# The ends of two graph attention layers, cut into blocks for ScalarE and VectorE, and a bias moved into the node product

## Chip, cores, metric

The kernel runs on one core of a Trainium2 chip. The metric is the device time of one execution in microseconds (us), the median of several runs. TensorE (PE in the profile, its weight loads PEld) multiplies matrices, VectorE (DVE) and ScalarE (ACT) work element by element on 128 partitions, GpSimd (POOL) here only issues gathers by index, SyncE (SP) issues plain transfers. The engines run on their own and are ordered by semaphores alone.

## What is computed

Four graph layers on 6250 nodes of 128 features and 100000 edges, each added to its input and followed by a layer norm. The change is in the second one, two attention layers (GAT) whose sum with the input is then normalised:

```python
h = x @ W_node + b_node
for l in range(2):
    g = h @ lyr_W[l]
    s = (g * att_src[l]).sum(-1);  d = (g * att_dst[l]).sum(-1)
    e = leaky_relu(s[src] + d[dst], 0.2)          # every edge, and a self loop for every node
    ex = exp(e - segment_max(e, dst)[dst])
    alpha = ex / segment_sum(ex, dst)[dst]
    h = segment_sum(g[src] * alpha[:, None], dst) + lyr_bias[l]
x = layernorm(x + h)
```

## The kernel before

**Layout.** The nodes lie in 49 blocks (NB) of 128 partitions, so a node array is a tile of 128 x 6272: `x` (x_rows), `gx` (gat_g, 131 columns a block: g, a column of ones, s, d) and `acc` (130 columns a block). GROUPS are 13 groups of four blocks, the last with one.

**Stages.** Every stage is one `Block`: each engine has its own list of instructions in it, and the next stage starts when all engines are through. For each of the two layers there are three stages, all in `gat_layer`:

1. `gat_nodes`. SP loads the weights (`loads`), PE transposes the rows, VectorE and ScalarE take turns in copying the transposed groups out of PSUM (L413, L420), PE multiplies by the weight (L832), VectorE adds `base` (L868) and SP stores the table for the gathers. VectorE computes the two attention columns of the weight at L857, after it has waited for all loads (L848, ahead of L849). In layer 0 the node projection W_node and its bias are folded into the weight and into `base`: `bn`, a column spread to 128x128, times `wx` (L823), added at L863.
2. `gat_edges`. 832 tiles of 128 edges in 16 chunks of 52. GpSimd gathers the rows by index (L917) into a ring of two chunks; for each chunk VectorE makes the spread tiles (L1001), computes weights from the transposed scores (`weights`, from the copy at L1008 on), rescales one block of `acc`, and in `sums` builds a selector for four tiles at a time (L1078) and adds PE's products to `acc` (L1089). ScalarE multiplies the gathered rows by their weights (L984).
3. The end of the layer, in `gat_layer` itself (L1125 to L1155). VectorE merges the self loop: small instructions over 128x49 up to `w_loop` (L1138) and `w_sum` (L1139), with one Exp on ScalarE (L1153). Then g3 = g3 * w_loop, acc = acc * w_sum, g3 = g3 + acc, g3 = g3 + bias, each one instruction over 128x6272 (L1140 to L1143). In layer 1 it adds `x` (L1147) and normalises with `norm_vector` and `norm_scalar`: a sum over features (L443), the mean taken off in four parts (L448), the square on ScalarE in four parts (L469), a sum of each (L452), the root on ScalarE (L471), reciprocal (L456) and the multiplication (L458).

**RowNorm** (L589 to L648), which the change calls and which the kernel already uses at the end of the first layer and of the program, works in halves (seven and six groups): `measure_vector` issues one statistics instruction (bn_stats, L606) a block, `vary_vector` one aggregate (bn_aggr, L611) a block and adds the epsilon (L613), `root_scalar` takes the root (L618), `scale_vector` makes reciprocal and shift (L623, L625); `normalise_scalar` handles groups 0 to 8 on ScalarE (L636), `normalise_vector` groups 9 to 12 on VectorE (L644). The end of the program issues it in this order, which the change takes over:

```python
for q in range(2):
    for g in norm.groups(q):
        ...                                  # add x into group g
        norm.measure_vector(e, g)
        if q and g == norm.groups(1)[1]:
            norm.scale_vector(e, 0)
    norm.vary_vector(e, q)
norm.scale_vector(e, 1)
norm.normalise_vector(e, self.val)
```

Of the kernel before, what the change touches and what calls it, by code (L numbers as in the profile page):

```python
# [10 lines left out]
ALU = mybir.AluOpType  # L11
# [774 lines left out]
def gat_nodes(k, c, w, layer, x, gx, node, d_parts, bias, table):  # L786
    name = f"gat{layer}"
    g3, xw = blocks3(gx, GROW), GROW if layer else F
    with ExitStack() as pre:
# [8 lines left out]
                 (bias[:, :], broadcast_row(w["L1_gnn_lyr_bias"][layer]))]  # L798
        if layer == 0:
            loads += [(wn[:, :], w["L1_gnn_W_node"]), (bn[:, 0:1], w["L1_gnn_b_node"].unsqueeze(1))]  # L800
# [4 lines left out]
        with k.nc.Block() as block:  # L805
# [10 lines left out]
            def _(e):  # L816
# [4 lines left out]
                e.wait_ge(*widened.at(1))  # L821
                if layer == 0:
                    e.matmul(k.psum[5][:, 0:GROW], bn[:, :], wx[:, :], start=True, stop=True)  # L823
                    e.matmul(k.psum[4][:, P:P + GROW], wn[:, :], wx[:, :], start=True, stop=True).then_inc(*folded.up())
                    e.wait_ge(*whole_in.at(1))
# [15 lines left out]
            def _(e):  # L841
# [7 lines left out]
                e.memset(wx[:, F:F + 1], 0.0).then_inc(*dve.up())  # L849
                if layer == 0:  # L850
                    e.tensor_copy(whole[:, 0:P], bn[:, 0:1].to_broadcast([P, P])).then_inc(*dve.up())
                    e.wait_ge(*wn_turned.at(1))
                    then(e.tensor_copy(wn[:, :], k.psum[4][:, 0:P]))
                    e.tensor_copy(bn[:, :], whole[:, 0:P]).then_inc(*dve.up())
# [5 lines left out]
                cols_vector(e, k, cols, turned, out_v)  # L860
                if layer == 0:
                    e.wait_ge(*folded.at(1))
                    e.tensor_tensor(base[:, :], base[:, :], k.psum[5][:, 0:GROW], ALU.add).then_inc(*dve.up())  # L863
                    e.tensor_copy(whole[:, :], k.psum[4][:, P:P + GROW]).then_inc(*whole_in.up())
# [15 lines left out]
def gat_edges(k, c, ed, name, acc, table, local_rows, d_parts):  # L880
    with ExitStack() as mid:
# [28 lines left out]
        with k.nc.Block() as block:  # L910
# [77 lines left out]
            def _(e):  # L988
# [107 lines left out]
                for cn in range(CHUNKS):  # L1096
# [3 lines left out]
                    sums(cn)  # L1100


def gat_layer(k, c, ed, w, layer, gx, x, acc, table, local_rows):
    name = f"gat{layer}"
    with ExitStack() as own:
        node, bias = k.sb(name + "_node", 8 * NB, ctx=own), k.sb(name + "_bias", F, ctx=own)
        d_parts = k.sb(name + "_d_parts", 3 * NB, BF16, ctx=own)
        stat = k.sb("ln1_stat", 3 * NB, ctx=own)
        gat_nodes(k, c, w, layer, gx if layer else x, gx, node, d_parts, bias, table)
        gat_edges(k, c, ed, name, acc, table, local_rows, d_parts)  # L1110
        acc3, nd = blocks3(acc, ROW), lambda j: node[:, j * NB:(j + 1) * NB]
        g3 = blocks3(gx, GROW)[:, :, 0:F]
        s, d = (blocks3(gx, GROW)[:, :, F + j] for j in (1, 2))
        has, loop, high, w_loop, w_sum, total = (nd(j) for j in range(2, 8))
        dve, compared, exped = k.begin("dve", "compared", "exped")
        norm = k.begin(*NORM)
        with k.nc.Block() as block:
            @block.vector
            def _(e):
# [19 lines left out]
                then(e.tensor_tensor(w_sum, w_sum, total, ALU.mult))  # L1139
                e.tensor_tensor(g3, g3, over(w_loop, F), ALU.mult).then_inc(*dve.up())  # L1140
# [1357 lines left out]
```

## Time and profile before

| | us |
|---|---|
| median of three runs | 8394.66 (8384.22 to 8396.07) |
| profiled execution | 8392.62 |
| its span, first to last instruction | 8390.8 |
| VectorE busy | 5152.7 (61%) |
| ScalarE busy | 1894.2 (23%) |
| GpSimd busy | 5677.4 (68%) |
| TensorE busy | 4942.6 (59%) |

Shares over the whole span are averages over stages with different limits; no engine is busy all the time. The trace gives every instruction with start, length, the idle time of its engine before it and what ended that idle time. Where rows of several instructions are merged, the length is from the first start to the last end, and xN is their count.

### The profile page before, as it was taken

Reading aid. Unit: us, or ns where it says so; the run is one execution under the profiler, and the core shown is the slowest. Engines: PE = TensorE matmul, PEld = TensorE weight load, DVE = VectorE, ACT = ScalarE, POOL = GpSimd, SP = SyncE. Lnnn points to the kernel's source line nnn. Section 1 sums busy time; section 2 is a strip of 40 time slices with the busy share of each in tenths; the row PEclk is TensorE's granted clock in tenths of the full one; section 3 lists DMA queues with packets and bytes.
Section 4 is the critical chain, followed back from the end, with each engine's and each line's share of the span. In section 5 each row is a group of like instructions: output and inputs, shape, how many; then the busy total and the mean of one; then the engine's idle time right before and its main releaser. Section 6 shows DMA issues by size and latency. Waiting matters only on the chain. (4 is left out here: it accounts for less than half of the span.)

```text
span 8390.8 us, 93373 instructions
## 1 busy us (share of the span) xinstructions
PE 4942.6 (59%) x23551; PEld 3198.0 (38%) x23667; DVE 5152.7 (61%) x19559; ACT 1894.2 (23%) x4819; POOL 5677.4 (68%) x5712
## 2 busy tenths in 40 slices
PE   3443443333323343299898889898778888443443
PEld 3333323333323333244333333333277777433333
DVE  4333354444444444676898888888887887633334
ACT  0000032222202222110223232323354545400001
POOL 7777717777647777311777777777767777377775
PEclk8555566666666666699999999999899999755555
DMA  2111112222222222187787888787767777111111
GB/s 73 52 51 51 48 43 77 77 77 77 66 69 77 77 77 76 39 324 312 253 252 246 249 247 247 244 247 242 212 190 211 211 212 211 36 51 51 52 52 51
DMA packets 434050, 1155.57 MB, mean 138 GB/s; under 512 B 105892, under 2 KB 147332, under 8 KB 420600
## 3 DMA queue, kind: packets, MB, share of 16 engines
q0 software_dynamic: 295984, 849.83, 34.8%
q1 hardware_dynamic: 123068, 275.14, 9.7%
q10 hardware_dynamic: 14476, 24.62, 0.9%
q8 instruction: 207, 3.39, 0.2%
q14 instruction: 315, 2.58, 0.1%
HBM read 1016.65 MB, written 132.52 MB: 137 GB/s over the span
## 5 line engine op out<-in xcount | busy, mean ns | idle before, releaser
L917 POOL DMA_INDIRECT gat_ring<-gat_table,psrc_idx x1664 | 1635.7, 983 | 789.9 <-issue 490.9
L576 DVE TENSOR_TENSOR acc<-acc,bank 128x129 f32 (+1 forms) x1664 | 480.3, 289 | 1253.8 <-PE bank L544 1208.9
L1843 POOL DMA_INDIRECT pair<-right_table,idx_r_idx x782 | 793.5, 1015 | 349.4 <-issue 207.0
L1994 POOL DMA_INDIRECT msg<-left_table,pidx_idx x832 | 806.5, 969 | 280.3 <-issue 235.0
L514 POOL DMA_INDIRECT gcn_sum_ring<-gcn_table,src_idx x782 | 775.8, 992 | 277.0 <-issue 237.7
L1843 POOL DMA_INDIRECT acc<-left_table,idx_l_idx x782 | 790.1, 1010 | 238.4 <-issue 203.6
L514 POOL DMA_INDIRECT gin_sum_ring<-in_x,src_idx x782 | 769.6, 984 | 250.6 <-issue 237.1
L1882 PE MATMUL bank<-pair,ident 128*128 128x512 f32 x1564 | 833.7, 615 | 71.6 <-DMA pair<-right_table,idx_r_idx 70.5
L1905 ACT ACTIVATE positive<-acc 128x512 f32<-128x512 f32 x782 | 492.5, 630 | 1566.9 <-DVE acc L1933 1566.9
L544 PE MATMUL bank<-gcn_sum_ring,gcn_sum_hot 128*128 x1664 | 420.1, 432 | 624.0 <-DMA gcn_sum_ring<-gcn_table,src_idx 613.4
L544 PE MATMUL bank<-gin_sum_ring,gin_sum_hot 128*128 x1664 | 403.0, 417 | 557.3 <-DMA gin_sum_ring<-in_x,src_idx 520.0
L1945 DVE CUSTOM_DVE_ANT_0 positive<-positive,bank 128x128 f32<-128x128 f32 x3128 | 702.2, 276 | 1.1 <-issue 0.2
L970 PE MATMUL bank<-gat_ring,gat_hot 128*128 128x130 f32 x3328 | 536.5, 312 | 269.4 <-DVE gat_hot L1078 269.3
L1879 PE MATMUL bank<-edge_w,feat 128*128 128x512 bf16 x2254 | 642.6, 392 | 40.8 <-DVE acc L1933 17.9
L544 PEld LDWEIGHTS bank<-gcn_sum_ring,gcn_sum_hot 128*128 128x128 f32 x1664 | 361.4, 320 | 682.8 <-issue 682.8
L1933 DVE TENSOR_TENSOR acc<-acc,bank 128x512 f32<-128x512 f32 x782 | 530.8, 679 | 129.3 <-PE bank L1882 127.1
L970 PEld LDWEIGHTS bank<-gat_ring,gat_hot 128*128 128x128 f32 x3328 | 461.7, 215 | 340.8 <-DVE gat_hot L1078 282.2
L544 PEld LDWEIGHTS bank<-gin_sum_ring,gin_sum_hot 128*128 128x128 f32 x1664 | 346.3, 308 | 614.2 <-issue 614.2
L1089 DVE TENSOR_TENSOR acc<-acc,bank 128x130 f32 x1664 | 480.4, 289 | 107.6 <-PE bank L970 63.5
L1008 DVE COPY gat_turned<-bank 52x256 f32<-52x256 f32 x32 | 13.3, 417 | 800.8 <-PE bank L947 800.8
L984 ACT ACTIVATE gat_ring<-gat_ring,gat_wt 128x129 f32<-128x129 f32 x1664 | 491.2, 389 | 1.0
L940 PE MATMUL bank<-gat_d_parts,gat_spread 128*128 x1664 | 207.0, 183 | 404.8 <-issue 202.2
(544 smaller groups left out, 9189.8 us busy)
## 6 DMA issues: line engine op xcount, KB each, us to landing
gat_place<-local_rows SPq DMA_DIRECT2D x128, 416.0 KB, 3.9
left_table<-rel_out SPq DMA_DIRECT2D x49, 1032.0 KB, 4.8
right_table<-rel_out SPq DMA_DIRECT2D x49, 1032.0 KB, 3.9
feat<-attr_rows SPq DMA_DIRECT2D x194, 256.0 KB, 5.8
gat_ring<-gat_table,psrc_idx POOLq DMA_INDIRECT x1664
types<-type_rows SPq DMA_DIRECT2D x98, 256.0 KB, 4.5
msg<-left_table,pidx_idx POOLq DMA_INDIRECT x832
gin_sum_ring<-in_x,src_idx POOLq DMA_INDIRECT x782, 2.5
```

Of the source, the lines that this page charges most:

```text
L514: e.indirect_dma_start(ring[:, at:at + F], None, table[:, :], bass.IndirectOffsetOnAxis(ap=ed["src"][:, i:i + 1], axis=0)).then_inc(*got[b ...
L544: m = e.matmul(sums(b, n), hot[b % NH][:, n * P:(n + 1) * P], ring[:, bass.ds(at[(b * Q + n) % BATCH], width)], start=True, stop=True)
L917: e.indirect_dma_start(ring[:, at:at + TROW], None, table[:, :], bass.IndirectOffsetOnAxis(ap=ed["psrc"][:, i:i + 1], axis=0)).then_inc(*g ...
L970: m = e.matmul(sums_of(q, n), hot[q % NH][:, n * P:(n + 1) * P], ring[:, at:at + TROW], start=True, stop=True)
L984: m = e.mul(row, row, wt[:, i % CT:i % CT + 1])
L1843: e.indirect_dma_start(to[j % NG][:, n * LROW:(n + 1) * LROW], None, tab[:, :], bass.IndirectOffsetOnAxis(ap=idx[:, i:i + 1], axis=0)).the ...
L1879: e.matmul(x, m, edge_w[:, q * LROW:q * LROW + HC], start=(q == 0), stop=False)
L1882: e.matmul(x, c["ident"][:, :], side(rights, i), start=False, stop=True).then_inc(*edge_made.up())
L1905: e.activation(positive[i % NA][:, :], side(lefts, i), ACT.Relu, scale=0.8).then_inc(*relued.up())
L1933: e.tensor_tensor(xs, xs, k.psum[bank_x[i % NX]][:, 0:HC], ALU.add).then_inc(*summed.up())
L1945: d = e.tensor_tensor_reduce(out=pos[:, s], in0=pos[:, s], in1=k.psum[bank_a[at % NE]][:, s], scale=1.0, scalar=0.0, op0=ALU.mult, op1=ALU ...
L1994: e.indirect_dma_start(rows[j % NG][:, n * LROW:(n + 1) * LROW], None, left[:, :], bass.IndirectOffsetOnAxis(ap=ed["pidx"][:, i:i + 1], ax ...
```

## The change

- In the end of both layers ScalarE multiplies `acc` by `w_sum`, one block an instruction, and counts up once a group (`scaled`). VectorE follows by group: one fused instruction a block, g3 * w_loop + acc. The three wide instructions and the add of the bias are gone.
- In layer 1 VectorE adds each group to `x` (128x512), issues the statistics instructions for it, and the rest of the norm is RowNorm on `x`, in place, with `scale_vector` of the first half behind the second group of the second half.
- The bias of layer 0 is not added at its end; it is folded into `base` in the nodes of layer 1, by the path that layer 0 has for `b_node`: a column load, two copies, a product on PE, an add. The broadcast load of the bias is left out in layer 0.
- The bias of layer 1 is added to `x` in the edge part of layer 1: one instruction for group cn behind the sums of chunk cn, for the chunks 0 to 12 (`shift`).

```diff
@@ -795,9 +795,8 @@
         tv = table[:, :].rearrange("(b p) f -> b p f", p=P)
         loads = [(wx[:, 0:F], w["L1_gnn_lyr_W"][layer]), (att[:, 0:F], broadcast_row(w["L1_gnn_att_src"][layer])),
                  (att[:, F:2 * F], broadcast_row(w["L1_gnn_att_dst"][layer])),
-                 (bias[:, :], broadcast_row(w["L1_gnn_lyr_bias"][layer]))]
-        if layer == 0:
-            loads += [(wn[:, :], w["L1_gnn_W_node"]), (bn[:, 0:1], w["L1_gnn_b_node"].unsqueeze(1))]
+                 (bn[:, 0:1], (w["L1_gnn_lyr_bias"][0] if layer else w["L1_gnn_b_node"]).unsqueeze(1))]
+        loads.append((bias[:, :], broadcast_row(w["L1_gnn_lyr_bias"][1])) if layer else (wn[:, :], w["L1_gnn_W_node"]))
         weight = wx if layer else whole
         loaded, turned, out_v, out_s, product, taken = k.begin("loaded", "turned", "out_v", "out_s", "product", "taken")
         dve, wn_turned, widened, folded, whole_in, stored = k.begin(
@@ -819,9 +818,11 @@
                     e.transpose(k.psum[4][:, 0:P], wn[:, :], c["ident"][:, :]).then_inc(*wn_turned.up())
                 cols_tensor(e, k, c, x, turned, out_v, out_s, xw)
                 e.wait_ge(*widened.at(1))
+                m = e.matmul(k.psum[5][:, 0:GROW], bn[:, :], wx[:, :], start=True, stop=True)
                 if layer == 0:
-                    e.matmul(k.psum[5][:, 0:GROW], bn[:, :], wx[:, :], start=True, stop=True)
-                    e.matmul(k.psum[4][:, P:P + GROW], wn[:, :], wx[:, :], start=True, stop=True).then_inc(*folded.up())
+                    m = e.matmul(k.psum[4][:, P:P + GROW], wn[:, :], wx[:, :], start=True, stop=True)
+                m.then_inc(*folded.up())
+                if layer == 0:
                     e.wait_ge(*whole_in.at(1))
                 e.wait_ge(*out_v.at(EVEN))
                 e.wait_ge(*out_s.at(ODD))
@@ -847,20 +848,20 @@
                 e.memset(base[:, F:F + 1], 1.0).then_inc(*dve.up())
                 e.wait_ge(*loaded.at(len(loads), 16))
                 e.memset(wx[:, F:F + 1], 0.0).then_inc(*dve.up())
+                then(e.tensor_copy(whole[:, 0:P], bn[:, 0:1].to_broadcast([P, P])))
                 if layer == 0:
-                    e.tensor_copy(whole[:, 0:P], bn[:, 0:1].to_broadcast([P, P])).then_inc(*dve.up())
                     e.wait_ge(*wn_turned.at(1))
-                    then(e.tensor_copy(wn[:, :], k.psum[4][:, 0:P]))
-                    e.tensor_copy(bn[:, :], whole[:, 0:P]).then_inc(*dve.up())
+                    e.tensor_copy(wn[:, :], k.psum[4][:, 0:P]).then_inc(*dve.up())
+                e.tensor_copy(bn[:, :], whole[:, 0:P]).then_inc(*dve.up())
                 for j in range(2):
                     e.wait_ge(*dve.now())
                     e.tensor_tensor_reduce(out=scratch[:, :], in0=wx[:, 0:F], in1=att[:, j * F:(j + 1) * F], scale=1.0,
                                            scalar=0.0, op0=ALU.mult, op1=ALU.add,
                                            accum_out=wx[:, F + 1 + j:F + 2 + j]).then_inc(*(widened if j else dve).up())
                 cols_vector(e, k, cols, turned, out_v)
+                e.wait_ge(*folded.at(1))
+                e.tensor_tensor(base[:, :], base[:, :], k.psum[5][:, 0:GROW], ALU.add).then_inc(*dve.up())
                 if layer == 0:
-                    e.wait_ge(*folded.at(1))
-                    e.tensor_tensor(base[:, :], base[:, :], k.psum[5][:, 0:GROW], ALU.add).then_inc(*dve.up())
                     e.tensor_copy(whole[:, :], k.psum[4][:, P:P + GROW]).then_inc(*whole_in.up())
                 e.wait_ge(*dve.now())
                 for j, (lo, hi) in enumerate(THREES):
@@ -877,7 +878,7 @@
 
 
 
-def gat_edges(k, c, ed, name, acc, table, local_rows, d_parts):
+def gat_edges(k, c, ed, name, acc, table, local_rows, d_parts, shift=None):
     with ExitStack() as mid:
         sb = lambda n, w, dt=F32, rows=P: k.sb(f"{name}_{n}", w, dt, rows, mid)
         NH, NP2, U = 3, 3, CT // GR
@@ -1098,6 +1099,11 @@
                     weights(cn)
                     rescale(cn)
                     sums(cn)
+                    if shift and cn < len(GROUPS):
+                        x, bias = shift
+                        lo, hi = GROUPS[cn]
+                        e.tensor_tensor(blocks3(x)[:, lo:hi, :], blocks3(x)[:, lo:hi, :],
+                                        bias[:, :].unsqueeze(1).to_broadcast([P, hi - lo, F]), ALU.add).then_inc(*zeroed.up())
 
 
 def gat_layer(k, c, ed, w, layer, gx, x, acc, table, local_rows):
@@ -1105,15 +1111,16 @@
     with ExitStack() as own:
         node, bias = k.sb(name + "_node", 8 * NB, ctx=own), k.sb(name + "_bias", F, ctx=own)
         d_parts = k.sb(name + "_d_parts", 3 * NB, BF16, ctx=own)
-        stat = k.sb("ln1_stat", 3 * NB, ctx=own)
         gat_nodes(k, c, w, layer, gx if layer else x, gx, node, d_parts, bias, table)
-        gat_edges(k, c, ed, name, acc, table, local_rows, d_parts)
+
+        gat_edges(k, c, ed, name, acc, table, local_rows, d_parts, (x, bias) if layer else None)
         acc3, nd = blocks3(acc, ROW), lambda j: node[:, j * NB:(j + 1) * NB]
-        g3 = blocks3(gx, GROW)[:, :, 0:F]
+        g3, x3 = blocks3(gx, GROW)[:, :, 0:F], blocks3(x)
         s, d = (blocks3(gx, GROW)[:, :, F + j] for j in (1, 2))
         has, loop, high, w_loop, w_sum, total = (nd(j) for j in range(2, 8))
-        dve, compared, exped = k.begin("dve", "compared", "exped")
-        norm = k.begin(*NORM)
+        compared, exped, scaled, summed, mixed = k.begin("compared", "exped", "scaled", "summed", "mixed")
+        norm = RowNorm(k, "ln1", x, own)
+        dve = norm.dve
         with k.nc.Block() as block:
             @block.vector
             def _(e):
@@ -1136,23 +1143,48 @@
                 then(e.tensor_tensor(total, total, w_loop, ALU.add))
                 then(e.reciprocal(total, total))
                 e.tensor_tensor(w_loop, w_loop, total, ALU.mult).then_inc(*dve.up())
-                then(e.tensor_tensor(w_sum, w_sum, total, ALU.mult))
-                e.tensor_tensor(g3, g3, over(w_loop, F), ALU.mult).then_inc(*dve.up())
-                then(e.tensor_tensor(acc3[:, :, 0:F], acc3[:, :, 0:F], over(w_sum, F), ALU.mult))
-                then(e.tensor_tensor(g3, g3, acc3[:, :, 0:F], ALU.add))
-                e.tensor_tensor(g3, g3, bias[:, :].unsqueeze(1).to_broadcast([P, NB, F]), ALU.add
-                                ).then_inc(*dve.up())
-                if layer == 1:
-                    e.wait_ge(*dve.now())
-                    e.tensor_tensor(g3, g3, blocks3(x), ALU.add).then_inc(*dve.up())
-                    norm_vector(e, stat, g3, blocks3(x), dve, *norm)
+                e.tensor_tensor(w_sum, w_sum, total, ALU.mult).then_inc(*mixed.up())
+                e.wait_ge(*dve.now())
+
+                def whole(g):
+                    lo, hi = GROUPS[g]
+                    e.wait_ge(*scaled.at(g + 1))
+                    for b in range(lo, hi):
+                        m = e.scalar_tensor_tensor(out=g3[:, b, :], in0=g3[:, b, :], scalar=w_loop[:, b:b + 1],
+                                                   in1=acc3[:, b, 0:F], op0=ALU.mult, op1=ALU.add)
+                    m.then_inc(*summed.up())
+
+                if layer == 0:
+                    for g in range(len(GROUPS)):
+                        whole(g)
+                else:
+                    for q in range(2):
+                        for g in norm.groups(q):
+                            lo, hi = GROUPS[g]
+                            whole(g)
+                            e.wait_ge(*summed.now())
+                            e.tensor_tensor(x3[:, lo:hi, :], x3[:, lo:hi, :], g3[:, lo:hi, :], ALU.add).then_inc(*dve.up())
+                            e.wait_ge(*dve.now())
+                            norm.measure_vector(e, g)
+                            if q and g == norm.groups(1)[1]:
+                                norm.scale_vector(e, 0)
+                        norm.vary_vector(e, q)
+                    norm.scale_vector(e, 1)
+                    norm.normalise_vector(e, x)
 
             @block.scalar
             def _(e):
                 e.wait_ge(*compared.at(2))
                 e.activation(node[:, 5 * NB:7 * NB], node[:, 5 * NB:7 * NB], ACT.Exp).then_inc(*exped.up())
+                e.wait_ge(*mixed.at(1))
+                for lo, hi in GROUPS:
+                    for b in range(lo, hi):
+                        m = e.mul(acc3[:, b, 0:F], acc3[:, b, 0:F], w_sum[:, b:b + 1])
+                    m.then_inc(*scaled.up())
                 if layer == 1:
-                    norm_scalar(e, stat, g3, blocks3(x), *norm)
+                    for q in range(2):
+                        norm.root_scalar(e, q)
+                        norm.normalise_scalar(e, q, x)
 
 
 def split_vector(e, x, rest, part, dve, done):
```

## Rows read from the trace of the kernel before

**Rows 1.** by stretches: length, busy PE PEld DVE ACT POOL (instructions), clock, DMA
```profile
2319.36:2350.30 30.94, 0.00 (x0) 0.00 (x0) 30.06 (x19) 0.28 (x1) 0.00 (x0) 0.53 0.00 0
...
2381.00:3499.70 1118.70, 415.91 (x2736) 344.59 (x2736) 516.62 (x1683) 251.00 (x864) 817.94 (x832) 0.65 0.28 75
3499.70:3565.80 66.10, 0.00 (x0) 0.00 (x0) 64.65 (x33) 7.86 (x7) 0.00 (x0) 0.52 0.00 0
```

**Rows 2.** timeline, end of layer 0: start, length, engine, line, operation, tiles, count
```profile
2323.27 0.20 DVE L1139 TENSOR_TENSOR gat_node<-gat_node 128x49 f32<-128x49 f32 x1
...
2343.56 6.69 DVE L1143 TENSOR_TENSOR gat_g<-gat_g,gat_bias 128x6272 f32<-128x6272 f32 x1
```

**Rows 3.** timeline, end of layer 1.
```profile
3503.65 0.20 DVE L1139 TENSOR_TENSOR gat_node<-gat_node 128x49 f32<-128x49 f32 x1
...
3552.88 1.28 ACT L471 ACT_TABLE_LOAD   x1
...
3559.04 6.69 DVE L458 TENSOR_TENSOR x_rows<-gat_g,ln_stat 128x6272 f32<-128x6272 f32 x1
```

**Rows 4.** timeline, edge part of layer 0: ScalarE's multiply by a column
```profile
1689.65 13.27 ACT L984 ACTIVATE gat_ring<-gat_ring,gat_wt 128x129 f32<-128x129 f32 x45
```

**Rows 5.** VectorE's fused instruction at L2384: its line (min/median/max ns), then the timeline
```profile
L2384 DVE SCALAR_TENSOR_TENSOR acc<-gcn_bias,gcn_dinv,gcn_h x49: 337/339/381, 7312.2 to 7324.9; 128x128 f32<-128x128 f32 x49
...
7312.24 12.99 DVE L2384 SCALAR_TENSOR_TENSOR acc<-gcn_bias,gcn_dinv,gcn_h 128x128 f32<-128x128 f32 x49 [3.66 <-PEq L2152]
```

**Rows 6.** timeline, end of the program (RowNorm)
```profile
8353.35 0.68 DVE L2403 TENSOR_TENSOR end_val<-end_val,x_rows 128x512 f32<-128x512 f32 x1
...
8354.07 0.87 DVE L606 BATCH_NORM_STATS2 end_raw<-end_val 128x6 f32<-128x128 f32 x4
8354.86 0.68 DVE L2403 TENSOR_TENSOR end_val<-end_val,x_rows 128x512 f32<-128x512 f32 x1
...
8363.96 1.95 DVE L611 BATCH_NORM_AGGREGATE end_mv<-end_raw 128x2 f32<-128x6 f32 x28
8365.95 0.18 DVE L613 TENSOR_SCALAR end_mv<-end_mv 128x28 f32<-128x28 f32 x1
...
8369.05 0.31 DVE L623 RECIPROCAL end_rstd<-end_root 128x28 f32<-128x28 f32 x1
...
8369.61 10.87 ACT L636 ACTIVATE end_val<-end_val,end_shift,end_rstd 128x128 f32<-128x128 f32 x28 [3.22 <-DVE end_shift L625]
...
8374.64 1.50 DVE L611 BATCH_NORM_AGGREGATE end_mv<-end_raw 128x2 f32<-128x6 f32 x21
...
8380.39 0.21 ACT L618 ACTIVATE end_root<-end_mv 128x21 f32<-128x21 f32 x1
...
8381.18 3.42 DVE L644 TENSOR_SCALAR end_val<-end_val,end_rstd,end_shift 128x128 f32<-128x128 f32 x13
```

**Rows 7.** timeline, nodes of layer 0, then layer 1; brackets: idle time before
```profile
1171.44 0.43 SPq L809 DMA_DIRECT2D gat_bn<-in_L_gnn_b_node  x1
1174.91 0.22 DVE L851 COPY gat_whole<-gat_bn 128x128 f32<-128x128 f32 x1 [5.34 <-issue]
...
2352.99 0.43 SPq L809 DMA_DIRECT2D gat_bias<-in_L_gnn_lyr_bias  x1
2355.98 0.06 DVE L849 MEMSET gat_w<- 128x1 f32 x1 [5.06 <-DMA gat_bias<-in_L_gnn_lyr_bias]
...
2367.74 10.74 DVE L868 TENSOR_TENSOR gat_g<-bank,gat_base 128x393 f32<-128x393 f32 x17 [1.12 <-PE bank L832]
```

**Rows 8.** edge part of layer 1: groups (busy, mean ns, idle), then L917 (min/median/max ns)
```profile
L917 POOL DMA_INDIRECT gat_ring<-gat_table,psrc_idx x832 | 817.9, 983 | 362.4 <-issue 244.1 <-POOLq L805 109.1 <-PE bank L970 9.1
...
L1008 DVE COPY gat_turned<-bank 52x256 f32<-52x256 f32 x16 | 6.7, 416 | 400.4 <-PE bank L947 400.4
...
L917 POOL DMA_INDIRECT gat_ring<-gat_table,psrc_idx x832: 938/944/1462, 2389.1 to 3459.3; - x167
```


## The prediction

> **What bounds the kernel now.** One core runs the stages one after another, each closed by a barrier of all engines, so what a stage loses or saves reaches the end in full unless an engine of the same stage covers it. I read three views in this order: the table by stretches, to see who works in the stages that the change touches; the timeline of the two layer ends, for the order; and the groups by line of the second layer's edge part, because the change puts new VectorE work there.
>
> In the table by stretches [rows 1] the end of layer 0 lasts 30.94 us with VectorE busy for 30.06 and ScalarE for 0.28; the end of layer 1 lasts 66.10 with VectorE at 64.65 and ScalarE at 7.86; TensorE and GpSimd do nothing in either. These two stretches are a chain on one engine. The edge part between them (1118.70 us) is another matter: VectorE is busy for 516.62 us, GpSimd for 817.94. There GpSimd's gathers set the pace. From the first to the last of them their idle time is 244.1 us of the constant 0.30 between two issues, and only 9.1 us are put down to a wait for TensorE's products; the 109.1 us lie before the first gather [rows 8].
>
> The profiled execution took 8392.62 us (span 8390.8), 2.0 below the median of the three runs, 8394.66. I make the sum on the trace and take it off the median.
>
> **The end of layer 0.** From the end of L1139 (2323.27 + 0.20 = 2323.47) to the end of L1143 (2343.56 + 6.69 = 2350.25) there are 26.78 us: four passes of 6.69 over 128x6272 [rows 2]. The change leaves one pass on VectorE, block by block (a fused multiply and add), and one on ScalarE; the pass of the bias goes elsewhere.
> ScalarE's multiply of 128x129 by a column, 45 in a row, took 13.27 us, 0.295 each [rows 4]; 49 take 14.45. VectorE's fused instruction of the same shape and operands, 49 in a row, took 12.99 us: each lasts 0.339, but they overlap, one every (12.99 - 0.339)/48 = 0.264 [rows 5]. A group of four is then 1.18 us on ScalarE and 3 x 0.264 + 0.339 = 1.13 on VectorE. So ScalarE sets the pace, VectorE follows a group behind, and what is left after ScalarE's last block is about 1.1 us. End: 0.03 + 14.45 + 1.1 = 15.6 us. Gain 26.8 - 15.6 = 11.2; I take 11.1.
> The ScalarE page of the Trainium skill ("ScalarE: Activation LUTs", Rules for kernel authors) would keep a plain mul on VectorE, since that engine is faster per element. By that advice the pass would stay there, nearly two passes of 0.26 a block in a row, and layer 0 would win about 1 us instead of 11. The row speaks for ScalarE here because it is idle, not because it is quick.
>
> **The end of layer 1.** From the end of L1139 (3503.85) to the end of L458 (3559.04 + 6.69 = 3565.73) there are 61.88 us, nine passes' worth [rows 3]. The new order is, but for the fused instructions, that of the end of the program, which the trace shows [rows 6]. A group there is an add over 512 columns (0.68, the statistics begin 0.72 after it) and four statistics instructions (0.87, the next add begins 0.79 after them): 1.51 us. Four fused instructions and one hand-over come to it: 1.13 + 0.04, so 2.68 us. ScalarE's 1.18 stays ahead; VectorE is the bound. Counted from 3503.85:
> - first group of ScalarE done, VectorE starts: 1.3
> - seven groups, 18.8: 20.1; 28 aggregates 1.95 and the epsilon 0.18 with hand-overs: 22.4
> - two groups, 5.4, on from 22.3: 27.7; reciprocal and shift 0.56: 28.2, and ScalarE starts its 28 normalising instructions, 10.87 us, done at 39.1
> - VectorE meanwhile: three groups 8.0, last block about 1.0, 21 aggregates 1.50, epsilon: 38.9
> - second root behind ScalarE's last at 39.0; from that root to the end of VectorE's 13 normalising instructions the end of the program took 8381.18 + 3.42 - 8380.39 = 4.2: 43.2.
> Gain 61.9 - 43.2 = 18.7. The table load ahead of the root, 1.28 us [rows 3], falls between ScalarE's last multiply (about 14.5) and the variance (22.4), so it costs nothing; without that gap it would cost its 1.28.
> The bound from above for the new instructions: no overlap, one every 0.339. Then layer 1 loses 49 x 0.075 = 3.6 and layer 0, now led by VectorE, 2.3. From below: as quick as a statistics instruction, 0.87/4 = 0.22, worth 2.2 in layer 1 and nothing in layer 0, where ScalarE leads. I take 0.264, measured on the same operation.
>
> **The bias of layer 0 goes into the nodes of layer 1.** One more load stands ahead of the last one on SP's queue; an issue takes 0.43, and VectorE waits for the last landing ([rows 7]: bias issued at 2352.99, the wait ends at 2355.98). That is 0.45 on the path. Then two copies of 128x128 (0.22 each) ahead of the reductions at L857, with hand-overs 0.45: both delay the first copy out of PSUM, for which TensorE waits. The product with the bias queues on TensorE behind the last transposes, and VectorE's add of it falls into the 1.12 us that VectorE waits for the first product [rows 7]; free, and at most about 0.3 without that cover. Sum +0.9. The nodes of layer 0 lose a load: 0.45 earlier, up to 0.95 if the small column, which took 1174.91 - 1171.87 = 3.04 from the end of its issue, is what landed last; the row of layer 1 says 2.56 for a broadcast. I take -0.6. Net +0.3, between -0.5 and +1.0.
>
> **The bias of layer 1 goes into the edge part.** Thirteen adds (twelve of 128x512 at 0.68 and one short) stand behind the sums of the chunks 0 to 12, ahead of the next chunk's spread tiles on VectorE. Queued behind them: the spread tiles, SP's place loads and TensorE's small products that follow from them. All that ends before VectorE's copy at L1008, in front of which it idles 400.4 us in 16 chunks, 25 each [rows 8]: 0.68 does not show there. What can show is GpSimd, since each delay of a gather moves the end. A gather takes 944 ns in the median, 938 at least, 983 in the mean, 1462 at most [rows 8]. The 0.039 over the median times 832 is 32 us; put on the 13 selector builds and 4 spread tiles of 16 chunks (272 instructions of VectorE from SBUF), that is 0.12 us each. Thirteen more give +1.5; the bounds are 0 and 13 x 0.52 = 6.8. A gain is excluded, it only adds work.
>
> **Sum.** -11.1 - 18.7 + 0.3 + 1.5 = -28.0. The execution of the trace would take 8364.6, the median 8366.7.
>
> **The rivals.**
> - *Small tiles do not overlap* (beside ScalarE's writes into the same tile): 0.339 each, 5.9 us back: 8372.6. Against it: 12.99 us for 49 [rows 5].
> - *GpSimd stands still for each shift*: the whole 0.68 is lost, 8.5 in place of 1.5: 8373.7. For it: gathers of up to 1462 ns exist. Against: the mean. The SBUF page of the Trainium skill ("SBUF — State Buffer", Who interferes with whom) has this rule: a VectorE instruction with two SBUF inputs and a GpSimd instruction that reads SBUF lock each other out, and the second waits for the first to finish. The trace agrees that there is an effect, with 0.12 us on average.
> - *The change does not do what it says*: ScalarE's multiplies and VectorE's work run one after the other. Layer 0 then takes 14.45 + 12.9 = 27.4, no gain, layer 1 loses 13.2 of its 18.7: total -5.5 + 1.8 = -3.7, 8391.0. Against it: the count goes up by group, and in the end of the program ScalarE normalises while VectorE measures [rows 6].
> - *Slower*: one mechanism, the shift in the edge part. GpSimd is the bound there, so a shift that held it for over 29.5/13 = 2.3 us each, say because gathers queue up behind it, would eat all. At 3 us: 39 against 29.5, 8404. The longest gather is 0.52 over the shortest, so this is far off.
>
> **How the numbers follow.** Forecast 0.76, no overlap 0.07, GpSimd still 0.07, one after the other 0.06, slower 0.04. About 0.2% (16.8 us) is what a measurement of this kernel can tell from no change; the first three lie beyond it, the fourth within. So faster 0.90, same 0.06, slower 0.04. Range: above, the bounds of both the fused instruction and the shifts, 8366.7 + 5.9 + 7.0 = 8379.6; below, -2.2 and -1.5 and -0.8 for the bounds, and some 5 because the three runs spread over 11.9 us: 8357. It leaves out the last two rivals.
>
> **What would show it.** The end of layer 0 about 15.6 us from L1139's successor, with ScalarE's 49 multiplies near 14.5 us without gaps and VectorE in groups behind it; the end of layer 1 about 43 us, VectorE without waits until the second root; the load of the root's table inside ScalarE's idle time; the gathers' mean near 985 ns; the wait at L849 (layer 1) some 0.45 later. Wrong would be: gaps between the fused instructions, a gather mean above 990, VectorE waiting for `scaled` in layer 1, or the waits at L1008 gone.

## The result, and the profile after

The median is 8359.44 us (8355.51 to 8366.98) beside 8395.36 for the kernel before in the same runs. The two medians lie 35.9 us apart; the ratio on record, with its interval, is 0.9964 [0.9954, 0.9973], which is 30.2 us faster (22.7 to 38.6). The forecast for the median was 8366.7: the measured one lies 7.3 below it, near the lower end of the range (8357). The profiled execution took 8364.58 us, its span 8362.8, 28.0 less than the one before. The forecast for it was 8364.6.

Two windows of the kernel after first, each cut at the points that the prediction used: from the end of `w_sum` (the product at L1139, now L1146) to the end of the last instruction of that layer's end. The columns are length, then busy time and instructions of TensorE, its weight loads, VectorE, ScalarE and GpSimd, the granted clock, the DMA share and GB/s.

```profile
2321.89:2337.49 15.60, 0.00 (x0) 0.00 (x0) 13.90 (x50) 14.41 (x49) 0.00 (x0) 0.50 0.00 0
3490.09:3533.37 43.28, 0.00 (x0) 0.00 (x0) 40.36 (x180) 30.11 (x88) 0.00 (x0) 0.50 0.00 0
```

Where layer 0's end had 26.78 us of VectorE alone [rows 2], both engines are now busy for 14 of 15.6 us. Layer 1's end went from 61.88 [rows 3] to 43.28, with VectorE the bound (40.36 busy). The timeline of layer 0's end in the kernel after (start, length, engine, line, operation, tiles, count, idle time before):

```profile
2321.69 0.20 DVE L1146 TENSOR_TENSOR gat_node<-gat_node 128x49 f32<-128x49 f32 x1
2321.93 14.41 ACT L1182 ACTIVATE acc<-acc,gat_node 128x128 f32<-128x128 f32 x49 [1.42 <-DVE gat_node L1146]
2323.32 14.17 DVE L1153 SCALAR_TENSOR_TENSOR gat_g<-gat_g,gat_node,acc 128x128 f32<-128x128 f32 x49 [1.43 <-ACT acc L1182]
2337.76 0.33 SPq L808 DMA_DIRECT2D gat_w<-in_L_gnn_lyr_W  x1
```

ScalarE runs without a gap, 0.294 a block; VectorE begins a group behind it and is held to its pace (14.17 for 49, where 12.99 were possible, [rows 5]). The same view of layer 1's end, the first group, the turn between the halves and the close:

```profile
3490.13 14.42 ACT L1182 ACTIVATE acc<-acc,gat_node 128x128 f32<-128x128 f32 x49 [1.42 <-DVE gat_node L1146]
3491.52 1.14 DVE L1153 SCALAR_TENSOR_TENSOR gat_g<-gat_g,gat_node,acc 128x128 f32<-128x128 f32 x4 [1.43 <-ACT acc L1182]
3492.69 0.69 DVE L1166 TENSOR_TENSOR x_rows<-x_rows,gat_g 128x512 f32<-128x512 f32 x1
3493.42 0.87 DVE L606 BATCH_NORM_STATS2 ln_raw<-x_rows 128x6 f32<-128x128 f32 x4
3494.21 1.13 DVE L1153 SCALAR_TENSOR_TENSOR gat_g<-gat_g,gat_node,acc 128x128 f32<-128x128 f32 x4
...
3504.56 1.28 ACT L618 ACT_TABLE_LOAD   x1
...
3510.38 1.95 DVE L611 BATCH_NORM_AGGREGATE ln_mv<-ln_raw 128x2 f32<-128x6 f32 x28
...
3518.39 10.88 ACT L636 ACTIVATE x_rows<-x_rows,ln_shift,ln_rstd 128x128 f32<-128x128 f32 x28 [5.58 <-DVE ln_shift L625]
...
3529.17 0.21 ACT L618 ACTIVATE ln_root<-ln_mv 128x21 f32<-128x21 f32 x1
...
3529.95 3.42 DVE L644 TENSOR_SCALAR x_rows<-x_rows,ln_rstd,ln_shift 128x128 f32<-128x128 f32 x13
```

A group comes every 2.69 us (3491.52 to 3494.21), the table load lies in ScalarE's idle time, and VectorE hardly waits.

The other stages changed by small amounts of both signs. The table gives stage lengths in us, each from the first instruction of a stage to that of the next in the timelines (first load of the nodes, first gather, first instruction of an end); "nodes" include the wait up to the first gather. The three columns on the right are traces of the experiments below. Those ran on three chips, on which the kernel before takes 8413 to 8417 us; "after again" is from one of them, its two neighbours from another. The relation edges are the edge part of a later layer, from its first gather to the first of its second pass over the edges.

| stage | before | after | before again | after again | both biases at the ends |
|---|---|---|---|---|---|
| nodes, layer 0 | 39.82 | 38.21 | 41.90 | 40.55 | 41.72 |
| end, layer 0 | 31.16 | 19.99 | 31.16 | 19.98 | 27.82 |
| nodes, layer 1 | 38.58 | 38.18 | 40.40 | 41.02 | 39.26 |
| gathers of layer 1, first to last | 1070.24 | 1069.67 | 1069.32 | 1071.56 | 1071.56 |
| end, layer 1 | 66.27 | 47.68 | 66.26 | 47.65 | 56.63 |
| relation edges | 2076.51 | 2082.08 | 2068.64 | 2071.04 | 2076.57 |

The ends repeat to 0.03 us. The relation edges, which the change does not touch, took between 2068.6 and 2082.1 over all the traces of this study, so the 5.6 us that they took more in the first pair says nothing of the change. Whole spans are thus less certain than the ends: the first pair differs by 28.0 us, the second by 22.9 (8401.5 to 8378.6). The medians of the timed runs differ by 35.9 and 32.8, and no trace tells what makes up the rest.

### The profile page after: what moved, and what is told of

Same layout as the page of the kernel before. It is cut to its first block and busy times, and to the rows that moved or that the text cites. A ratio compares the mean times of both kernels' runs of the same rounds, so it can differ in the third digit from the quotient of the medians.

```text
span 8362.8 us, 93733 instructions
## 1 busy us (share of the span) xinstructions
PE 4940.9 (59%) x23553; PEld 3194.0 (38%) x23669; DVE 5131.4 (61%) x19781; ACT 1930.3 (23%) x4950; POOL 5680.4 (68%) x5712
## 5 line engine op out<-in xcount | busy, mean ns | idle before, releaser
L1911 PE MATMUL bank<-edge_w,feat 128*128 128x512 bf16 x2254 | 642.1, 392 | 41.9 <-DVE acc L1965 19.1
L1009 DVE COPY gat_turned<-bank 52x256 f32<-52x256 f32 x32 | 13.3, 417 | 792.2 <-PE bank L948 792.2
```

The source lines that it names most:

```text
L1911: e.matmul(x, m, edge_w[:, q * LROW:q * LROW + HC], start=(q == 0), stop=False)
```

## The experiments

Each kernel was timed beside the kernel before on the same chip. The diffs stand against the change and are cut to the lines that matter, with three dots for what is left out. Where a text says that a stage is so much longer, it is set against the change's second trace.

**The change again.**

> The change itself, unaltered, for a closer time and as a second profile of it on the chip of the three runs beside it. By the sum of my steps 28.0 us faster than before; if the first timing was right in full, 36. The two layer ends of its trace should repeat to 0.1 us (15.6 and 43.3).

8383.26 us against 8416.03, ratio 0.9962 [0.9948, 0.9975]: 32 us, between the 28.0 of the steps and the 36 of the first timing, and the interval (21 to 44) allows both. The ends took 15.6 and 43.3 again (19.98 and 47.65 by stage in the table).

**The kernel before, for its stages.**

> The kernel before, unaltered, so that each stage can be set against the change and its variants on the chip that ran them. Its layer ends should repeat (26.8 and 61.9 us). What is asked are the nodes and the edge parts, where the second profile of the change differs by 1 to 3 us from the first: if the change did it, the nodes of layer 1 take 38.6 us here, as in the first profile of the kernel before, against 41.0 in the second profile of the change; if the chip or the execution did it, 40 to 42.

8413.54 us against 8413.33, ratio 1.0002 [0.9992, 1.0012]. Ends 31.16 and 66.26, nodes of layer 1 40.40 where the first trace of the same kernel has 38.58. So these nodes differ by 1.8 us between two traces of one kernel; the 2.8 between the two traces of the change (38.18 and 41.02) are for the most part of that kind.

**One engine after the other.** ScalarE counts once, at the end of its 49 multiplies.

```diff
-                    e.wait_ge(*scaled.at(g + 1))
+                    e.wait_ge(*scaled.at(1))
...
-                    m.then_inc(*scaled.up())
+                m.then_inc(*scaled.up())
```

> The change, but ScalarE counts up once, after all 49 multiplies, so VectorE can start its fused instructions only then; the work is the same. My theory: the gain of layer 0's end is overlap. From the combined weights to the last fused instruction 14.45 + 12.9 = 27.4 us instead of 15.6, about 11.8 more, and the end of layer 1 about 13 longer (43.3 to 56), the whole 24 to 25 us slower than the change. Rival (the two engines hardly overlap in the change, and the gain is that of fewer passes): under 5 us slower.

8412.16 against 8416.89, ratio 0.9997 [0.9987, 1.0007]: the timed runs no longer show a gain. The timeline of layer 0's end:

```profile
2330.53 0.20 DVE L1146 TENSOR_TENSOR gat_node<-gat_node 128x49 f32<-128x49 f32 x1
2330.76 14.41 ACT L1182 ACTIVATE acc<-acc,gat_node 128x128 f32<-128x128 f32 x49 [1.42 <-DVE gat_node L1146]
2345.28 12.95 DVE L1153 SCALAR_TENSOR_TENSOR gat_g<-gat_g,gat_node,acc 128x128 f32<-128x128 f32 x49 [14.55 <-ACT acc L1182]
2358.51 0.33 SPq L808 DMA_DIRECT2D gat_w<-in_L_gnn_lyr_W  x1
```

From 2330.73 to 2358.23 are 27.5 us instead of 15.6, and the end of layer 1 is 13.1 longer (60.78 by stage, still 5.5 shorter than before). By stage that is 25 us together, as expected. Without the overlap layer 0's end is no shorter than before (31.90 by stage against 31.16), although a pass and the bias are gone from it: the gain there needs the overlap of the two engines. That it needs the moved bias as well is seen further down.

**The multiply on VectorE.**

```diff
-                    e.wait_ge(*scaled.at(g + 1))
+                    for b in range(lo, hi):
+                        m = e.tensor_scalar(acc3[:, b, 0:F], acc3[:, b, 0:F], w_sum[:, b:b + 1], None, ALU.mult)
+                    m.then_inc(*scaled.up())
+                    e.wait_ge(*scaled.now())
...
-                for lo, hi in GROUPS:
-                    for b in range(lo, hi):
-                        m = e.mul(acc3[:, b, 0:F], acc3[:, b, 0:F], w_sum[:, b:b + 1])
-                    m.then_inc(*scaled.up())
```

> The change, but VectorE itself makes the multiply by the weights of the edge sums, block by block ahead of its fused instructions, and ScalarE none. My theory: a block multiply costs VectorE 0.22 to 0.26 each, nothing of it hidden: the end of layer 0 takes 24 to 27.5 us instead of 15.6, that of layer 1 grows by 9 to 12 us, the whole is 18 to 24 us slower. Rival (the Trainium skill, "ScalarE: Activation LUTs", Rules for kernel authors: a plain mul belongs on VectorE, which is faster per element): at most 5 us slower, or faster.

8407.76 against 8416.89, ratio 0.999 [0.998, 0.9999]. One group in its timeline, and the start of the next:

```profile
2331.03 0.88 DVE L1153 TENSOR_SCALAR acc<-acc,gat_node 128x128 f32<-128x128 f32 x4
2331.95 1.14 DVE L1157 SCALAR_TENSOR_TENSOR gat_g<-gat_g,gat_node,acc 128x128 f32<-128x128 f32 x4
2333.00 0.86 DVE L1153 TENSOR_SCALAR acc<-acc,gat_node 128x128 f32<-128x128 f32 x4
```

A group takes 1.97 us (2331.03 to 2333.00) against ScalarE's 1.18; the ends are 8.7 and 9.8 us longer by stage (28.69 and 57.50). VectorE is the quicker engine for the multiply (0.22 a block against 0.294), as the Trainium skill has it ("ScalarE: Activation LUTs", Rules for kernel authors), and yet the multiply belongs on ScalarE here, since VectorE is the engine that the stage waits for. The prediction put this version of layer 0's end about 1 us below the kernel before; it is 2.5 below (28.69 against 31.16), because the multiply takes 0.22 and not 0.26. Cutting has its price: multiply and fused instruction by blocks take 1.97/4 = 0.49 us a block, while three wide passes of 6.69 that do the same work take 0.41.

**The old normalisation behind the blocks.** Layer 1's end by blocks, then one wide add of `x` and `norm_vector`/`norm_scalar` as before.

```diff
+                for g in range(len(GROUPS)):
+                    whole(g)
+                if layer == 1:
+                    e.wait_ge(*summed.now())
+                    e.tensor_tensor(g3, g3, x3, ALU.add).then_inc(*dve.up())
+                    norm_vector(e, stat, g3, x3, dve, *norm)
...
+                    norm_scalar(e, stat, g3, x3, *norm)
```

> The change, but the end of layer 1 after the blocks goes on as before the change: one wide add of x into the sum (6.7 us) and the normalisation by wide passes, without the statistics instruction; the biases stay where the change put them. My theory: sharing and the moved bias are worth 11.1 us in this end as in layer 0's, and the statistics instruction with its overlap the other 7.5, so the end takes 50 to 52 us instead of 43.3 and the whole is 7 to 8 us slower than the change. Rival (the statistics instruction brings nearly all of the 18.6): the end takes 58 us or more, 15 slower.

8391.61 against 8416.89, ratio 0.9969 [0.9959, 0.998]. The end of layer 1 takes 55.07 by stage, 7.4 more than with the statistics instruction. So the 18.6 us of this end are 11.2 for the sharing and the moved bias, as in layer 0, and 7.4 for the statistics instruction and its order; what each of these two has of the 7.4, no run tells.

**Layer 0 alone.** The end of layer 0 by blocks, its bias in the nodes of layer 1; the end of layer 1 wide, with its bias, and nothing in the edge part.

```diff
-        gat_edges(k, c, ed, name, acc, table, local_rows, d_parts, (x, bias) if layer else None)
+        gat_edges(k, c, ed, name, acc, table, local_rows, d_parts, None)
...
+                if layer == 1:
+                    then(e.tensor_tensor(w_sum, w_sum, total, ALU.mult))
+                    e.tensor_tensor(g3, g3, over(w_loop, F), ALU.mult).then_inc(*dve.up())
...
+                    norm_vector(e, stat, g3, x3, dve, *norm)
+                    return
...
```

> The end of layer 0 by blocks and its bias in the nodes of layer 1, as in the change; the end of layer 1 wide and with its bias there, as before the change, nothing in the edge part. My theory: layer 0's end is 11.1 us shorter than before, the nodes cost nothing or win up to 1, the rest is as before: 11 to 13 us faster than before. Rival (what the bias's product adds to the nodes of layer 1 eats a share): under 9.

8403.21 against 8416.03, ratio 0.9984 [0.9975, 0.9993]: 12.8 us, within the 11 to 13 expected, with an end of 19.98 where the kernel before has 31.16.

**Both biases back at the ends**, by groups of 128x512 on VectorE behind the fused instructions; nodes and edge part as before.

```diff
+                    e.wait_ge(*summed.now())
+                    e.tensor_tensor(g3[:, lo:hi, :], g3[:, lo:hi, :], bias[:, :].unsqueeze(1).to_broadcast([P, hi - lo, F]),
+                                    ALU.add).then_inc(*summed.up())
...
```

> The change, but each layer's bias is added at that layer's end, by groups of 128x512 on VectorE behind the fused instructions; nodes and edge parts as before the change. My theory: VectorE, already the slower of the two or equal to ScalarE, takes every add in full: the end of layer 0 is 7.5 to 8.8 us longer than in the change (15.6 to 23 or 24), that of layer 1 8.5 to 9 (43.3 to 52), less what the nodes (0.9 at most) and the edge part (1.5) cost: 14 to 18 us slower than the change. Rival (moving the biases costs as much as it saves elsewhere): under 5.

8401.69 against 8413.33, ratio 0.9986 [0.9976, 0.9995], so 11.6 us faster than before, where the change itself has 32: the moved biases are worth about 20 us by the timed runs, somewhat more than the 14 to 18 expected, and 7.8 + 9.0 = 16.8 in the ends of the two traces, as expected of these. The intervals of the timed runs are wide enough for both. With its bias layer 0's end takes 27.82 us, only 3.3 less than before. So the two halves of its 11.2 us are worth little alone: the overlap with the bias left there gives 3.3, the moved bias with all the work on VectorE 2.5 (the multiply on VectorE, above).

**The shift left out, and eight times.** First without the adds of layer 1's bias, then with each add done eight times in place.

```diff
-        gat_edges(k, c, ed, name, acc, table, local_rows, d_parts, (x, bias) if layer else None)
+        gat_edges(k, c, ed, name, acc, table, local_rows, d_parts, None)
```

```diff
-                        e.tensor_tensor(blocks3(x)[:, lo:hi, :], blocks3(x)[:, lo:hi, :],
-                                        bias[:, :].unsqueeze(1).to_broadcast([P, hi - lo, F]), ALU.add).then_inc(*zeroed.up())
+                        for _ in range(8):
+                            e.tensor_tensor(blocks3(x)[:, lo:hi, :], blocks3(x)[:, lo:hi, :],
+                                            bias[:, :].unsqueeze(1).to_broadcast([P, hi - lo, F]), ALU.add
+                                            ).then_inc(*zeroed.up())
+                            e.wait_ge(*zeroed.now())
```

> The change without the bias of layer 1 (its 13 adds to x in the edge part are left out, so the result lacks that bias). Forecast as put before: the gathers of layer 1, first to last, take 1.5 us less than in the change. Rival 1 (GpSimd stands still for each): 8.5 less. Rival 2 (hidden wholly): within 0.3.

> The change, but each add of layer 1's bias into x behind a chunk's sums stands there eight times (x so gets eight times the bias: another result, the other work is the same), 91 more VectorE instructions of two SBUF inputs, 0.65 us each for 128x512. Forecast as put before: 0.12 us of GpSimd's gathers for each, so the edge part of layer 1 grows by 11 us and the gathers' mean from 982 to 995 ns. Rival 1 (GpSimd stands still for each): 59 us, mean 1053. Rival 2 (hidden wholly, as the trace of the change reads): under 2 us.

Without them: 8385.73 us beside the change's 8383.26, and 1071.11 us for the gathers beside 1071.56; single traces of one kernel differ by more, so this run settles nothing. Eightfold: 8391.34 against 8416.89, ratio 0.9972 [0.996, 0.9983], and the gathers take 1078.75. The groups by line of the edge part of layer 1 (busy, mean ns, idle before and its causes), first of the change's second trace, then of this kernel:

```profile
L918 POOL DMA_INDIRECT gat_ring<-gat_table,psrc_idx x832 | 819.3, 985 | 354.0 <-issue 244.1 <-POOLq L804 100.8 <-PE bank L971 9.1
```

```profile
L918 POOL DMA_INDIRECT gat_ring<-gat_table,psrc_idx x832 | 826.5, 993 | 354.4 <-issue 245.3 <-POOLq L804 101.2 <-PE bank L971 7.9
```

```profile
L1106 DVE TENSOR_TENSOR x_rows<-x_rows,gat_bias 128x512 f32<-128x512 f32 (+1 forms) x104 | 68.6, 660 | 3.1
```

The gathers are busy for 7.2 us more, and nothing else on GpSimd moved. With 91 adds more that is 0.08 us each, of 0.66 that an add lasts: neither hidden nor a standstill. The seven traces with thirteen adds vary from 817.4 to 821.1 us of busy gathers, so by this one run the price lies between about 0.06 and 0.10. At 0.08 thirteen cost 1.0, which is worked out from this run; too small to be seen by itself. VectorE's time for the 91 more adds comes for the most part out of its wait ahead of the copy of the transposed scores (L1009), which falls from 394.1 to 336.7 us.

**GpSimd adds `x`**, a version that might beat the change. GpSimd adds `x` into the scaled `acc` group by group, VectorE's fused instructions wait for that and write the new `x`, and VectorE's add at L1166 goes.

```diff
+            if layer:
+                @block.gpsimd
+                def _(e):
+                    for g, (lo, hi) in enumerate(GROUPS):
+                        e.wait_ge(*scaled.at(g + 1))
+                        e.tensor_tensor(acc3[:, lo:hi, 0:F], acc3[:, lo:hi, 0:F], x3[:, lo:hi, :], ALU.add
+                                        ).then_inc(*widened.up())
...
```

> The change, and in the end of layer 1 GpSimd adds x to the scaled edge sums group by group, so that VectorE's fused instructions write the new x and its own add of 128x512 (0.69 a group) goes. If GpSimd and VectorE work beside each other: a group of VectorE falls from 2.67 to 1.96 us, the end from 43.3 to about 36, the kernel 6 to 8 us faster than the change. Rival (they hold each other up where the fused instruction reads two tensors from SBUF): GpSimd's add, about 1.45 us by its kind elsewhere in the trace, and the fused group, 1.13, come in turn: 2.6 a group, within 1.5 us of the change.

8389.26 against 8416.03, ratio 0.997 [0.9958, 0.9981], and the end of layer 1 is 3.2 us longer than in the change (50.86 by stage). Its timeline:

```profile
3503.84 14.68 POOL L1179 TENSOR_TENSOR acc<-acc,x_rows 128x512 f32<-128x512 f32 x13 [44.98 <-ACT acc L1189]
3505.13 4.76 DVE L1154 SCALAR_TENSOR_TENSOR x_rows<-gat_g,gat_node,acc 128x128 f32<-128x128 f32 x4 [2.69 <-POOL acc L1179]
3509.93 0.87 DVE L606 BATCH_NORM_STATS2 ln_raw<-x_rows 128x6 f32<-128x128 f32 x4
3510.72 3.94 DVE L1154 SCALAR_TENSOR_TENSOR x_rows<-gat_g,gat_node,acc 128x128 f32<-128x128 f32 x4
3514.69 0.88 DVE L606 BATCH_NORM_STATS2 ln_raw<-x_rows 128x6 f32<-128x128 f32 x4
3515.48 3.19 DVE L1154 SCALAR_TENSOR_TENSOR x_rows<-gat_g,gat_node,acc 128x128 f32<-128x128 f32 x4
...
3519.49 1.12 DVE L1154 SCALAR_TENSOR_TENSOR x_rows<-gat_g,gat_node,acc 128x128 f32<-128x128 f32 x4
3520.65 0.87 DVE L606 BATCH_NORM_STATS2 ln_raw<-x_rows 128x6 f32<-128x128 f32 x4
```

While GpSimd adds, four fused instructions take 4.76 us, about one for each of GpSimd's adds (14.68 us for 12.25 groups, 1.20 each); the next fours take 3.94 and 3.19, and as soon as GpSimd has finished (3518.52) they take 1.12. The statistics, which read one tensor, keep their 0.87 throughout. Both expectations missed: work beside each other was wrong, and taking turns was too kind, because GpSimd ran ahead with all its groups and lost no time itself.

**The same, paced.** GpSimd begins an add only when VectorE has finished the fused instructions of the group ahead.

```diff
                         e.wait_ge(*scaled.at(g + 1))
+                        if g:
+                            e.wait_ge(*summed.at(g))
```

> GpSimd adds x as in the variant before, but each of its adds waits until VectorE has ended the fused instructions of the group ahead, so that it lies beside the statistics (one tensor from SBUF) and never beside a fused instruction (two). If the slow fused instructions there (3.2 to 4.8 us for four) came from GpSimd's adds, each four take 1.13 again, a group 1.13 + 1.13 + two hand-overs = 2.4 instead of 2.67, and the end 40 to 41.5 us instead of 43.3. Rival (the statistics are held up as well, or GpSimd's start is late): 2.7 or more a group, no gain.

8377.26 against 8413.33, ratio 0.9959 [0.9945, 0.9972]. Its timeline:

```profile
3505.01 1.14 DVE L1154 SCALAR_TENSOR_TENSOR x_rows<-gat_g,gat_node,acc 128x128 f32<-128x128 f32 x4 [2.69 <-POOL acc L1181]
3506.18 0.87 DVE L606 BATCH_NORM_STATS2 ln_raw<-x_rows 128x6 f32<-128x128 f32 x4
3506.29 1.18 POOL L1181 TENSOR_TENSOR acc<-acc,x_rows 128x512 f32<-128x512 f32 x1 [1.40 <-DVE x_rows L1154]
3507.51 1.14 DVE L1154 SCALAR_TENSOR_TENSOR x_rows<-gat_g,gat_node,acc 128x128 f32<-128x128 f32 x4 [0.45 <-POOL acc L1181]
...
3540.75 3.42 DVE L644 TENSOR_SCALAR x_rows<-x_rows,ln_rstd,ln_shift 128x128 f32<-128x128 f32 x13
```

The fused instructions are back at 1.14 and the statistics at 0.87 beside GpSimd's 1.18. A group takes 2.50 us (3505.01 to 3507.51), VectorE waiting 0.45 of it for GpSimd. The end is 41.9 us long (3502.32 to 3544.17) instead of 43.3, somewhat above the 40 to 41.5 that were expected, since a group takes 2.50 and not 2.4; it is the shortest of all these kernels. Its 1.4 us are seen in the trace; the timed runs cannot tell the kernel from the change.

## Why the prediction was right, and where it was not

- *End of layer 0*: 15.6 forecast, 15.60 measured. ScalarE led with 0.294 a block, as forecast. The runs bear out both halves of the step: without the overlap the gain is gone (31.90), and with the bias left at the end 3.3 of 11.2 us remain.
- *End of layer 1*: 43.2 forecast, 43.28 measured, with the points on the way: ScalarE's 28 normalising instructions began 28.30 after the start (28.2 forecast) and were done at 39.18 (39.1), the last root stood at 39.08 (39.0). The price of the fused instruction, taken from [rows 5], and the order of RowNorm from [rows 6] carried over unchanged. The bound of 3.6 us for fused instructions without overlap was set too high: the price of a group already has one full 0.339 in it, so it is 12 x 3 x 0.075 = 2.7. That only widened the range.
- *Bias of layer 0 in the nodes of layer 1*, +0.9 forecast: -0.4 in the first pair of traces. The two copies cost what was put down (0.45): VectorE's reductions began 0.52 after the wait for the loads, 2343.49 against 2342.97, where it was 0.10 before (2356.08 against 2355.98). The load did not, as SP's issues show, one of the kernel before and then those of the kernel after:

```profile
2351.38 1.56 SPq L809 DMA_DIRECT2D gat_att<-in_L_gnn_att_dst  x1
```

```profile
2338.62 0.42 SPq L808 DMA_DIRECT2D gat_att<-in_L_gnn_att_dst  x1
2339.09 0.88 SPq L808 DMA_DIRECT2D gat_bn<-in_L_gnn_lyr_bias  x1
2340.01 0.43 SPq L808 DMA_DIRECT2D gat_bias<-in_L_gnn_lyr_bias  x1
2342.97 0.22 DVE L851 COPY gat_whole<-gat_bn 128x128 f32<-128x128 f32 x1 [4.82 <-issue]
```

  The kernel before had one issue of 1.56 us among three of 0.33 to 0.43; here one of 0.88 stands, so the queue ended its last issue 2.68 us after its first began, with one load more, against 2.90 before. The step that failed is "an issue takes 0.43 ... that is 0.45 on the path": it took the length of an undisturbed issue, where in 18 of the 26 node stages of the thirteen traces one issue of the queue lasts 0.87 to 1.84 us. In the experiments the nine kernels with this product took 41.0 on average from first load to first gather, the two without it 39.8, so +1.2. But the two ran on one chip and eight of the nine on two others; on the chip that had both kinds the one kernel with the product took 40.16, +0.3. What the term is worth stays open between -0.4 and +1.2.
- *Nodes of layer 0*, -0.6 forecast: -1.6 in the first pair; in the experiments 40.95 on average for the nine, 41.8 for the two with the load, -0.9, with the same reserve for the chips. Direction and order of size hold.
- *The bias of layer 1 in the edge part* (`shift`), +1.5 forecast: 1.0 by the eightfold run. The rival that GpSimd stands still for each is out (8.5 for thirteen, 59 for the 91 more, against 7.2 measured). The price of 0.12 was 0.04 too high; it had put all of the gathers' time over their median on VectorE's instructions from SBUF, and no run tells what else is in it. In the first pair of traces this part got 0.6 shorter, but it varies by up to 4 us from trace to trace (1069.67 to 1073.46 over those with the 13 adds).
- *The sum*: -28.0 on the trace, measured -28.0, and that is partly luck. The ends gave -29.8, as forecast; the nodes gave -2.0 where +0.3 was forecast, and the gathers of layer 1 -0.6 where +1.5 was. These 4.4 us came back from stages that the change does not touch: +5.6 in the relation edges, -1.3 in the others together. The ends decide the result; their 29.8 is what every trace of the change repeats. The medians fell by more than the forecast, 35.9 and 32.8, which the steps do not explain.

## What to carry to other kernels

Where a stage is a chain of wide passes on one engine and another engine idles, cut the passes into groups and hand them over by count: the overlap can pay even where the second engine is slower for each element and small instructions cost more than wide ones. Look as well for a pass that can leave the stage, since here the overlap alone gave 3.3 of 11.2 us. Price each group from a row of the same operation and shape in the same trace, and see which engine then sets the pace. Before giving GpSimd a share, see whether its instructions read memory while VectorE's have two inputs there; if so, pace them beside VectorE's one-input instructions.

## What was not expected of the hardware

A GpSimd add of two tensors held VectorE's fused two-input instructions to about one for each add (1.13 us for four became 4.76), lost nothing itself, and left the one-input statistics alone. A two-input add of VectorE held GpSimd's gathers by index for only 0.08 us of its 0.66. The Trainium skill ("SBUF — State Buffer", Who interferes with whom) has the lock between a GpSimd instruction that reads SBUF and a VectorE instruction with two SBUF inputs; the traces agree for the adds, with these 4.76 us, and show far less for the gathers, which the prediction had set against the same rule. Whether a gather is held in that way at all, no run tells.
